# Two result buffers and one buffer for the rectified layer in a woven experts-and-attention block

### What does this kernel compute?

```python
h = jnp.square(jax.nn.relu(xf @ w1.T)) @ w2.T     # xf (T, 512), w1 (256, 512), w2 (512, 256)
acc = acc + g[:, None] * h                        # over the 32 experts
# linear attention, for each chunk c of 64 tokens
scum = jnp.cumsum(kv, axis=2)
out = gc * (einsum(qc, scum) / (einsum(qc, zcum) + 1e-6))
```

### What was edited?

The buffer `ex_y` for results gets two sets, used in turn, so the result of expert i waits for the adds of expert i-2 and not i-1. The buffer `ex_relu` shrinks from two sets to one, so the rectified layer of expert i waits for the low half of expert i-1 and not i-2. The adds themselves, and their order, stay.

```diff
--- before.py
+++ after.py
@@ -636,10 +636,10 @@
         xg = ex("xg", [P, XR, RW])
         gate = ex("gate", [P, XR])
         xT = ex("xT", [P, 2, 2, DC, BS], F16)
-        relu = ex("relu", [P, 2, MC * BS])
+        relu = ex("relu", [P, MC * BS])
         hh = ex("hh", [P, 2, MC * BS], F16)
         hl = ex("hl", [P, 2, MC * BS], F16)
-        y = ex("y", [P, BT, D])
+        y = ex("y", [P, 2, BT, D])
         gathered = [m.sem(f"ex_gathered{i}") for i in range(XR)]
         staged = m.ex_staged
         w_hi, w_lo = m.sem("ex_w_hi"), m.sem("ex_w_lo")
@@ -742,7 +742,7 @@
                     at = i * BT + half
                     pool.wait_ge(y_done[half], i + 1)
                     pool.indirect_dma_start(m.sum_dram, bass.IndirectOffsetOnAxis(ap=m.places[:, at:at + 1], axis=0),
-                                            y[:, half, :], None, compute_op=ALU.add).then_inc(summed[half], 16)
+                                            y[:, i % 2, half, :], None, compute_op=ALU.add).then_inc(summed[half], 16)
 
             def sines(j, x):
                 pool.wait_ge(biased[x], j + 1)
@@ -799,26 +799,26 @@
 
             def relu_of(i):
                 act.wait_ge(up_done, i + 1)
-                if i >= 2:
-                    act.wait_ge(lo_done, i - 1)
-                act.activation(relu[:, i % 2, :], m.bank[:, UP, :], ACT.Relu,
+                if i:
+                    act.wait_ge(lo_done, i)
+                act.activation(relu[:, :], m.bank[:, UP, :], ACT.Relu,
                                scale=ROOT_HS / (XS * WS)).then_inc(relu_done, 1)
                 act.wait_ge(relu_done, i + 1)
-                act.activation(relu[:, i % 2, :], relu[:, i % 2, :], ACT.Square).then_inc(squared, 1)
+                act.activation(relu[:, :], relu[:, :], ACT.Square).then_inc(squared, 1)
 
             def high(i):
                 act.wait_ge(squared, i + 1)
                 if i >= 2:
                     act.wait_ge(down_done, i - 1)
-                act.activation(hh[:, i % 2, :], relu[:, i % 2, :], ACT.Copy).then_inc(hi_done, 1)
+                act.activation(hh[:, i % 2, :], relu[:, :], ACT.Copy).then_inc(hi_done, 1)
 
             def results(i):
                 at = i * BT % XR
                 act.wait_ge(down_done, i + 1)
                 act.wait_ge(gate_read, i * BT + 1)
-                if i:
-                    act.wait_ge(summed[0], 16 * i)
-                act.activation(y[:, 0, :], m.bank[:, DOWN, :], ACT.Copy, scale=gate[:, at:at + 1]).then_inc(y_done[0], 1)
+                if i >= 2:
+                    act.wait_ge(summed[0], 16 * (i - 1))
+                act.activation(y[:, i % 2, 0, :], m.bank[:, DOWN, :], ACT.Copy, scale=gate[:, at:at + 1]).then_inc(y_done[0], 1)
 
             def exps(j, x):
 
@@ -896,15 +896,15 @@
 
             def low(i):
                 dve.wait_ge(hi_done, i + 1)
-                dve.tensor_tensor(hl[:, i % 2, :], relu[:, i % 2, :], hh[:, i % 2, :], ALU.subtract).then_inc(lo_done, 1)
+                dve.tensor_tensor(hl[:, i % 2, :], relu[:, :], hh[:, i % 2, :], ALU.subtract).then_inc(lo_done, 1)
 
             def results(i):
                 at = (i * BT + 1) % XR
                 dve.wait_ge(down_done, i + 1)
                 dve.wait_ge(gate_read, i * BT + 2)
-                if i:
-                    dve.wait_ge(summed[1], 16 * i)
-                dve.tensor_scalar(y[:, 1, :], m.bank[:, DOWN + 1, :], gate[:, at:at + 1], None,
+                if i >= 2:
+                    dve.wait_ge(summed[1], 16 * (i - 1))
+                dve.tensor_scalar(y[:, i % 2, 1, :], m.bank[:, DOWN + 1, :], gate[:, at:at + 1], None,
                                   ALU.mult).then_inc(y_done[1], 1)
 
             def bias(j, x):
```

### Where does the old version spend its time?

How to read it: one execution, slowest core, us unless ns; L and a number is a source line. 1 busy time by engine, 2 the same in 40 slices (tenths; PEclk the granted TensorE clock), 3 DMA queues, 4 the chain that set the end, 5 groups by cost and what they waited for, 6 DMA issues and landing times. The chain is left out here.

```text
span 812.4 us, 11673 instructions; the slowest of 8 cores (796.7 to 812.4 us)
## 1 busy us (share of the span) xinstructions
PE 590.1 (73%) x4397; PEld 360.7 (44%) x4397; DVE 459.4 (57%) x770; ACT 352.1 (43%) x506; POOL 321.5 (40%) x238
## 2 busy tenths in 40 slices
PE   0599937887987869969598699880038361977997
PEld 0475424654654536536365375440034331543443
DVE  5566954545636435454456453532878864786532
ACT  1535553643636536364455453631250031125673
POOL 1245357346565284554744656331032830110000
PEclk9799969989998979989889888785557766898999
DMA  7597206477867877778677886755096157010000
GB/s 224 155 304 170 104 17 175 118 193 154 221 157 193 217 139 211 199 158 221 147 200 209 170 209 159 145 100 117 19 313 228 27 79 86 10 54 2 3 2 27
DMA packets 48286, 114.47 MB, mean 141 GB/s; under 512 B 8896, under 2 KB 12608, under 8 KB 43840
## 3 DMA queue, kind: packets, MB, share of 16 engines
q1 hardware_dynamic: 33888, 79.05, 33.2%
q0 software_dynamic: 14336, 34.61, 23.4%
HBM read 90.14 MB, written 22.97 MB: 139 GB/s over the span
## 5 line engine op out<-in xcount | busy, mean ns | idle before, releaser
L744 POOL DMA_INDIRECT sum_scratch<-ex_y,m_places x64 | 111.7, 1746 | 124.8 <-DMA sum_scratch<-ex_y,m_places 58.0
L907 DVE TENSOR_SCALAR ex_y<-bank,ex_gate 128x512 f32<-128x512 f32 x32 | 24.0, 751 | 137.4 <-DMA sum_scratch<-ex_y,m_places 134.0
L733 POOL DMA_INDIRECT ex_xg<-rows_scratch,m_tokens x64 | 87.6, 1368 | 19.7 <-issue 13.1
L1049 PE MATMUL bank<-m_ident,ex_xg 128*128 128x128 f16 x512 | 42.7, 231 | 60.0 <-ACT ex_xT L798 58.9
L821 ACT ACTIVATE ex_y<-bank,ex_gate 128x512 f32<-128x512 f32 x32 | 22.0, 689 | 145.9 <-DMA sum_scratch<-ex_y,m_places 126.7
L878 DVE SCALAR_TENSOR_TENSOR ex_wl<-m_ex_stage,ex_wh 128x2048 f16<-128x2048 f32 x32 | 74.9, 2340 | 1.3 <-ACT ex_wh L792 0.9
L60 PE MATMUL bank<-ex_xT,ex_wh 128*128 128x256 f16 x256 | 71.8, 280 | 1.7 <-ACT ex_relu L804 0.9
L61 PE MATMUL bank<-ex_xT,ex_wh 128*128 128x256 f16 x256 | 71.7, 280 | 0.0
L62 PE MATMUL bank<-ex_xT,ex_wl 128*128 128x256 f16 x256 | 71.6, 280 | 0.0
L1049 PEld LDWEIGHTS bank<-m_ident,ex_xg 128*128 128x128 f16 x512 | 35.2, 104 | 69.2 <-issue 64.6
L792 ACT ACTIVATE ex_wh<-m_ex_stage 128x2048 f16<-128x2048 f32 x32 | 61.1, 1908 | 5.8 <-PEq L238 3.9
(11 more groups left out here) (280 smaller groups left out, 1499.3 us busy)
## 6 DMA issues: line engine op xcount, KB each, us to landing
m_ex_stage<-in_WE SPq DMA_DIRECT2D x34, 1024.0 KB, 8.6
m_x<-in_x SPq DMA_DIRECT2D x16, 256.0 KB, 5.7
la_side<-in_w1T SPq DMA_DIRECT2D x16, 256.0 KB, 3.3
la_side<-in_w2T SPq DMA_DIRECT2D x16, 256.0 KB, 3.1
m_stage<-in_w1T SPq DMA_DIRECT2D x4, 1024.0 KB, 16.3
m_stage<-in_w2T SPq DMA_DIRECT2D x4, 1024.0 KB, 17.2
rows_scratch<-ln_xt SPq DMA_DIRECT2D x8, 256.0 KB, 2.3
sum_scratch<-rt_acc SPq DMA_DIRECT2D x1, 2048.0 KB, 7.8
```

Of the source, the lines that this page charges most:

```text
L733: pool.indirect_dma_start(xg[:, t % XR, :], None, m.rows_dram, bass.IndirectOffsetOnAxis(ap=m.tokens[:, t:t + 1], axis=0)).then_inc(gather ...
L744: pool.indirect_dma_start(m.sum_dram, bass.IndirectOffsetOnAxis(ap=m.places[:, at:at + 1], axis=0), y[:, half, :], None, compute_op=ALU.ad ...
L1049: mm = pe.transpose(to[:, a, c, :], x[:, at:at + P], m.ident16[:, :])
```

### What were the times without the change?

| what | before |
|---|---|
| median of 3 runs | 814.69 us (812.61 to 814.86) |
| profiled execution, its time | 815.01 us |
| span of its slowest core (7) | 812.4 us |
| spans of the 8 cores | 796.7 to 812.4 us |
| PE (TensorE) busy | 590.1 us, 73% |
| DVE (VectorE) busy | 459.4 us, 57% |
| ACT (ScalarE) busy | 352.1 us, 43% |
| POOL (GpSimd) busy | 321.5 us, 40% |
| DMA moved | 114.47 MB, mean 141 GB/s |
| gather of rows, x64 | 1368 ns each on POOL, median 5.5 us to landing |
| scatter-add of results, x64 | 1746 ns each on POOL, median 7.7 us to landing |

### What was predicted before the run?

In the woven block, where no engine is full, the prediction took the chain of scatter-adds as what remains, 52.6 us per four experts. Gaining 3.1 us in each of 7.7 cycles, 24 us in all, gave 790 us, range 774 to 806.

### Faster or slower?

New time over old: 0.9588, so faster.

| | before | after |
|---|---|---|
| median (lowest to highest), 4 runs each | 814.61 us (812.61 to 814.86) | 787.94 us (779.49 to 799.74) |
| ratio to before | | 0.9588, 95% interval 0.9553 to 0.9624 |
| profiled execution, its time | 815.01 us | 779.49 us |
| span of its slowest core (7 in both) | 812.4 us | 777.6 us |

The kernel became faster. The median of after contains executions in which a die ran at a lower clock (0.79 to 0.82), and the ratio leaves these out, so it is the better measure: 0.9588 of 814.61 us is 781.0 us, a gain of 33.6 us.

A forecast was written before the change was run, and what follows sets the result against it.

The forecast's parts named there:

- ScalarE comes late to the evacuation: Woven block, 150 to 555 us: TensorE idles 51.9 us because ScalarE stood 117.6 us before its result for the previous scatter-add.
- the 17.9 us step: Worst step of the scatter-add chain, 429.05 to 446.98: falls to 12.4 us, a step set by landing alone, giving 5.5 us.
- The cycle of four experts: Scatter-add chain over four experts, 52.6 us before: becomes about 47, and seven to eight cycles give 38 to 44 us.
- TensorE's clock falls from 0.91 to 0.85: Should the clock fall with TensorE 93% busy, its 43.6 us per cycle becomes 46.7.
- forecast cycle of 49.5 us: Cycle of four experts with the lower clock and the attention's waits: nears 49.5, leaving 3.1 us for each of 7.7 cycles.
- the load on the DMA engines rises: Woven block: the DMA share rises from 0.77 to 0.86, and landing, already most of a step, lengthens.
- What remains is the chain of scatter-adds: With the wait gone from ScalarE and VectorE, scatter-adds still go one after another, repeating over four experts, 52.6 us before.
- the single buffer for the rectified layer is free: ScalarE's wait for VectorE's low half of the expert before: under 0.2 us per expert, 5 us at most, inside the 24.
- the deduction: Little more than half of 38 to 44 us is booked, for lower clock, attention's waits and longer landing: 24 us.

### Why was the prediction right, and where it was not?

The prediction gave 790 us, 774 to 806 us, faster. The measured median is 787.94 us. By the ratio 0.9588 the time is 781.0 us, a gain of 33.6 us where 24 were forecast.

- **Main cause: VectorE's wait for the add before its result.** With the second result buffer for VectorE alone (and the rectified layer in one buffer) the kernel took 785.04 us, ratio 0.9614: 31.4 of the 33.6 us. With it for ScalarE alone it took 823.60 us, ratio 1.0088. VectorE's wait is dear because a step of the linear attention stands behind it in program order. GpSimd's product with the sines (`la_t`), and with it its gathers and the next add, wait for the biased rows (`la_a`) of that step; ScalarE, before its next evacuation of gathered rows (`ex_xT`), waits for the rotated keys (`la_f`) in it. Moving this step ahead of the waiting result, buffers untouched, gave 786.88 us, ratio 0.9666. Issuing VectorE's add first, so that its wait ends one add earlier, gave ratio 0.9803.
- **Failed step: that ScalarE comes late to the evacuation, for which TensorE stood 51.9 us, because of its own 117.6 us before its result.** ScalarE was the last link the waits named, not the cause. With a second buffer for ScalarE alone it stood 8.10 us for VectorE one instruction later, the evacuation came no earlier there, and the kernel was 0.9% slower. The prediction freed VectorE's wait too, but gave it no part in TensorE's idle time.
- **Right: the 17.9 us step.** The chain of adds repeats every four experts, and its longest step took 17.9 us. The prediction read the 8.48 us that GpSimd stood there before the sines as VectorE's queue behind the same wait, and put the step at 12.4 us after the change. It became 11.0 us, with 0.75 us before the sines. The cycle of four experts it foretold before any deduction, 47 us, compares with 48.3 measured on the slowest core and 46.9 on the mean of eight.
- **Failed step, and a mis-sized term: that TensorE's clock falls from 0.91 to 0.85 and, with the waits of the attention, takes back 2.4 of the 5.5 us per cycle.** It rose. Over 155 to 500 us the granted clock went from 0.91 to 0.97. The gaps after which TensorE ran at 0.50 (404 to 412 us before) became fewer and shorter, and a stretch of 34 us at 0.81, whose cause is not shown, went too. The forecast cycle of 49.5 us was 48.3, and the gain per cycle 4.2 us, not 3.1, over six cycles; the experts before the first of these gave another 6.1 us. Something was taken back all the same, for the longest step gave 6.9 us and the cycle 4.2; the clock was not what took it.
- **Partly right: the load on the DMA engines rises.** The share went from 0.78 to 0.88 (155 to 500 us), where 0.77 to 0.86 was forecast. The gathers' median to landing rose from 5.7 to 7.5 us and that of the weights from 8.2 to 9.7 us (200 to 500 us), and TensorE now waits 21.3 us for gathered rows. But the adds, whose landing was to lengthen, came down from a median of 8.5 to 7.6 us.
- **Partly right: "What remains is the chain of scatter-adds".** With the adds in two chains over two arrays, half of the sum left out, the kernel took 771.70 us, ratio 0.9423. So the chain still cost some 13 us. But on the slowest core the cycles stayed (48.1 and 48.3 us), and all of the difference lay in the last experts (47.1 us from the last sines to the last add, 56.3 after the change). On four of the eight cores the cycle did fall, to 43.6 to 44.6 us.
- **Right: the single buffer for the rectified layer is free.** Alone it took 815.09 us, ratio 0.9977; the forecast was 5 us at most (its own 0.2 us for each of 32 experts would be 6.4).

The time came near although the cause was put on the wrong engine, because the change frees both. That 790 us lies so close to the median is in part luck: the sum without its deduction gave 38 to 44 us, the deduction rested in part on a clock that did the opposite, and the measured 33.6 us lies between.

### What carries over to other kernels?

A wait in an in-order engine costs what stands behind it, not its own length: ScalarE waited 116.3 us for the adds, more than before, in the kernel that was 31.4 us faster. So look who waits for the instructions behind the wait, and before buying a second buffer try to move them ahead of it; here that gave 27 of the 33.6 us for no memory. Where two engines wait for the same chain, free one at a time: the profile names the last releaser, and the other may stand right behind it. And look at all cores: with the adds in two chains the slowest core's cycle stayed while four others' fell by 1.5 to 4.7 us.

### What did the hardware show that was not expected?

More work in less time went with a higher TensorE clock: over 155 to 500 us it rose from 0.93 to 0.96 on core 3 and from 0.91 to 0.97 on core 7. Behind each of the seven longest gaps of core 7 before, some 4 to 8 us each, came a stretch at 0.50, so a gap's price was more than its length. The kernel before also shows a granted clock of 0.81, in window after window of 2 us in which TensorE was busy: 34 us of the stretch on core 7 and 132 us on core 0, whose clock rose from 0.86 to 0.96. The kernel after has none of it in this stretch on these cores. What grants it is open. The Trainium skill ("PSUM — Partial Sum Buffer", "Engine vs sequencer instructions") calls the queues of ScalarE, VectorE and GpSimd strict FIFO; the traces agree, as in 401.64 to 403.03 us on VectorE, where the rotated keys came only behind the held result.
